# Attention scores turned round: queries on the partitions, softmax along the rows, probabilities transposed on TensorE

**Profiler page.** One profiled execution on the slowest core, in us unless ns is written; L12 is line 12 of the kernel. 1 busy time (PEld: TensorE's weight loads), 2 busy tenths in 40 slices (PEclk: granted clock), 3 DMA queues, 4 the chain that ended last, 5 costly groups with the idle time before them and its releaser, 6 DMA issues.

```text
span 169.9 us, 2687 instructions; the slowest of 8 cores (167.6 to 169.9 us)
## 1 busy us (share of the span) xinstructions
PE 141.3 (83%) x986; PEld 99.4 (58%) x986; DVE 113.0 (66%) x189; ACT 77.3 (45%) x152; POOL 89.6 (53%) x78
## 2 busy tenths in 40 slices
PE   0899797897999998999999987589999849769930
PEld 0458786795865554564564555367777637448810
DVE  6866458624455359825935949824999899993970
ACT  3364312237394152664778694921634880200210
POOL 5272000040818845738699898960975298840230
PEclk9999999659999999999999999858999996969996
DMA  3556599900002400000000000000000002031022
GB/s 72 176 166 145 175 265 281 267 12 0 0 0 67 125 0 2 0 4 0 0 0 4 2 0 0 4 0 0 2 4 0 0 2 104 23 123 62 4 98 98
DMA packets 3571, 9.71 MB, mean 57 GB/s; under 512 B 480, under 2 KB 480, under 8 KB 3552
## 3 DMA queue, kind: packets, MB, share of 16 engines
q1 hardware_dynamic: 2272, 5.25, 10.8%
q0 software_dynamic: 1280, 4.23, 8.0%
HBM read 7.38 MB, written 2.10 MB: 56 GB/s over the span
## 4 chain that ended last, share of the span: by engine, by line
PE 53%; DVE 31%; issue 5%; DMA 3%; POOL 2%; ACT 2%; POOLq 0%; DVEq 0%; ACTq 0%
PE pair L1306 9%; DVE neg_max_short L1591 8%; DVE bank L1610 8%; DVE weights_then_rows L1646 7%; PE pair L1238 7%; PE bank L1277 7%; PE pair L1324 7%; PE bank L1216 5%; PE pair L1266 4%; PE pair L1216 4%; DMA xg<-x_rows,token_at 3%; PE bank L1293 3%; PE bank L1338 2%; PE pair L1226 2%; DVE bank L1613 2%
## 5 line engine op out<-in xcount | busy, mean ns | idle before, releaser
L1764 POOL TENSOR_TENSOR prob_sum_short<-prob_sum_short,prob_short 128x768 f32<-128x768 f32 (+1 forms) x23 | 33.7, 1467 | 31.8 <-ACT prob_short L1440 29.8
L1591 DVE TENSOR_REDUCE neg_max_short<-pair 128x2 f32<-128x576 f32 x40 | 29.9, 756 | 18.8 <-PE pair L1238 18.6
L1440 ACT ACTIVATE prob_short<-pair,tail 128x768 f32<-128x768 f32 (+1 forms) x40 | 28.7, 739 | 29.5 <-PE pair L1266 29.3
L1646 DVE SCALAR_TENSOR_TENSOR weights_then_rows<-xg,weights_then_rows 128x512 f32<-128x512 f32 x28 | 29.3, 1072 | 0.4
L1266 PE MATMUL pair<-q_parts_short 64*128 64x384 f32 (+1 forms) x240 | 25.5, 321 | 2.2 <-ACT prob_short L1440 1.6
L1277 PE MATMUL bank<-prob_short,v_short 128*64 128x384 f32 (+1 forms) x160 | 24.6, 421 | 0.0
L1764 POOL TENSOR_TENSOR prob_sum_short<-prob_short 128x768 f32<-128x768 f32 (+1 forms) x8 | 11.8, 1472 | 22.3 <-ACT prob_short L1440 22.3
L1266 PEld LDWEIGHTS pair<-q_parts_short 64*128 64x128 f32 x240 | 19.0, 193 | 7.5 <-issue 4.7
L1238 PE MATMUL pair<-q_parts_short 64*128 64x288 f32 x80 | 15.4, 398 | 7.1 <-DVE neg_max_short L1591 5.3
L1238 PEld LDWEIGHTS pair<-q_parts_short 64*128 64x128 f32 x80 | 7.7, 193 | 18.8 <-DVE neg_max_short L1591 12.3
L1610 DVE RECIPROCAL bank<-bank 128x384 f32<-128x384 f32 (+1 forms) x8 | 15.7, 1964 | 3.5 <-PE bank L1293 3.4
(11 more groups left out here) (125 smaller groups left out, 241.1 us busy)
## 6 DMA issues: line engine op xcount, KB each, us to landing
x_by_channel<-x SPq DMA_DIRECT2D x2, 1024.0 KB, 8.5
weights_then_rows<-wqT SPq DMA_DIRECT2D x1, 1024.0 KB, 6.9
weights_then_rows<-woT SPq DMA_DIRECT2D x1, 1024.0 KB, 13.3
wo_by_row<-wo SPq DMA_DIRECT2D x1, 1024.0 KB, 15.5
xg<-x_rows,token_at POOLq DMA_INDIRECT x8, 3.7
out<-weights_then_rows,token_at POOLq DMA_INDIRECT x8, 2.7
mask<-maskT SPq DMA_DIRECT2D x1, 4.0 KB, 1.8
```

Source lines behind the costliest of these rows:

```text
L1440: taken(nc.scalar.activation(r.prob[:, step % PROBS, :, 0:nq], s[:, :, 0:nq], ACT.Exp, bias=m.tail[:, i:i + 1], scale=SCALE), ("S", u, i))
L1591: taken(nc.vector.tensor_reduce(r.neg_max[:, u % 2, a, :, i - tiles_of(u)[0]], s[:, :, 0:HALF], AX.X, ALU.max, negate=True), ("M", u, i, a))
L1646: ins = nc.vector.scalar_tensor_tensor(y, m.xg[:, j, tap:tap + D], m.xg[:, j, PAD + D + tap:PAD + D + tap + 1], y, ALU.mult, ALU.add)
L1764: nc.gpsimd.tensor_tensor(total, first, r.prob[:, step % PROBS, :, 0:nq], ALU.add).then_inc(m.summed, 1)
```

**Old kernel.**

| | before |
|---|---|
| time, median of 3 (lowest to highest) | 172.55 us (171.38 to 173.67) |
| profiled execution: its own time, span of its slowest core | 172.01 us, 169.9 us |
| TensorE busy | 141.3 us (83%) |
| VectorE busy | 113.0 us (66%) |
| ScalarE busy | 77.3 us (45%) |
| GpSimd busy | 89.6 us (53%) |
| chain that ended last | TensorE 53%, VectorE 31%, issue 5%, DMA 3%, GpSimd 2%, ScalarE 2% |

**Reference program.**

```python
# x: (8, 512, 1024), cond: (8, 1024) of 0 and 1 (about half are 1); Wq, Wo: (512, 512)
xt = transpose(x, (0, 2, 1)); q = xt @ Wq.T
qh = q.reshape(B, T, 8, 64).transpose(0, 2, 1, 3)
scores = 64 ** -0.5 * einsum('bhqd,bhkd->bhqk', qh, qh)
logits = (scores * cmask + (1 - cmask) * -1e30) * rmask      # mask of keys, then of queries
ctx = einsum('bhqk,bhkd->bhqd', softmax(logits), qh)
x = x + transpose(ctx_merged @ Wo.T, (0, 2, 1))
x = x + causal_depthwise_conv(x, w=cond, taps=8)             # over the 512 channels, one row of taps for each token
```

**Change tried.** A unit is now a pair of heads for one tile of 128 queries: 16 units for tiles 0 to 3 (tile by tile, four pairs each) and 4 units for the half tile, in which the two heads stand together on the 128 partitions. Scores have queries on the partitions and 576 keys along the row, in one pair of banks for each head, so that a unit of two heads takes all four banks of scores. VectorE adds the mask of keys, scales and finds the row's extremum in one instruction, ScalarE exponentiates a row and sums it, and TensorE transposes the probabilities (four full tiles for each head, and the fifth half tile at the start of the next unit), which ScalarE (head 0) and VectorE (head 1) copy to SBUF for the product with the values. The reciprocal is taken of one number for each row and is widened, transposed and multiplied in. The separate maxima, the shift product, the sums on GpSimd and the products for the denominators are gone. The diagonals of valid tokens are made later, and tokens are transposed with the identity. The output projection of a tile follows its four units.

```diff
+        for n in range(UNITS):      # Order: 20 units; joint(n) is n >= 16
+            row = [(("S", n), (0, 1, 2, 3) if not joint(n) else (2 * (n % 2), 2 * (n % 2) + 1))]
+            if n:
+                row += self._probabilities(n - 1)[:1] + between.get(n, []) + self._probabilities(n - 1)[1:]
+                row += [(("R", n - 1), (O_BANK,))] + beside.get(n, []) + [(("O", n - 1), (O_BANK,))]
+            else:
+                row += beside.get(n, [])
+            row += behind.get(n, [])
...
+        between = {1: [(("Q", 2, 0), (N_BANK,))], 2: [(("Q", 3, 0), (N_BANK,))], 3: [(("V", 3, 0), (N_BANK,))]}
+        beside = {0: [(("Q", 1, 1), (O_BANK,)), (("V", 0, 0), (N_BANK,)), (("V", 0, 1), (4,))],
+                  1: [(("Q", 2, 1), (4,))],
+                  2: [(("Q", 3, 1), (4,))],
+                  3: [(("V", 3, 1), (4,))],
+                  4: [(("MEAN",), (N_BANK,))],
+                  5: [(("MB",), (N_BANK,))],
+                  6: [(("W", 0), (N_BANK,))],
+                  8: [(("C", 0), (N_BANK,))],
+                  10: [(("W", 1), (N_BANK,))],
+                  13: [(("W", 2), (N_BANK,))],
+                  15: [(("C", 2), (N_BANK,))],
+                  17: [(("W", 3), (N_BANK,))]}
+        behind = {1: [(("V", 1, 0), (N_BANK,)), (("V", 1, 1), (5,))],
+                  2: [(("V", 2, 0), (N_BANK,)), (("V", 2, 1), (5,))],
+                  3: [(("F",), (N_BANK,))]}
...
+    def turn(out, rows):
+        return nc.tensor.matmul(out, rows, m.ident[:], start=True, stop=True, is_transpose=True)
...
+    def scores(n):
+        t, p = unit(n)
+        taken(("Q", p, 1))
+        claim(("S", n))             # waits for the exponentials of unit n - 1
+        if n:
+            wait(pe, m.fifth_taken, n - 2)
+            turn_fifth(n - 1)
...
+        for term, (own, other) in enumerate(((1, 1), (1, 0), (0, 1))):
+            for a in range(2):
+                keys = slice(a * HALF, (a + 1) * HALF)
...
+                    for hh in range(2):
+                        rows = slice(hh * DK, (hh + 1) * DK)
+                        last = nc.tensor.matmul(m.pairs[hh][:, a, 0:HALF], r.q_parts[rows, p, own, t * P:(t + 1) * P],
+                                                r.q_parts[rows, p, other, keys], **flags)
+        made(last, ("S", n))
+    def turn_probabilities(key):
+        kind, n = key
+        s = claim(key)
+        hh = 1 if kind == "PV" else 0
+        pe.wait_ge(m.exps, exps_to(n) if joint(n) or hh else exps_to(n) - 1)
+        for i in range(NT - 1):
+            last = turn(s[:, i * P:(i + 1) * P], r.prob[:, n % 2, hh, i * P:(i + 1) * P])
+        made(last, key)
+    def context(n):
+        t, p = unit(n)
+        s = claim(("O", n))
+        if t == 0:
+            taken(("V", p, 1))
+        taken(("PA", n))
+        if not joint(n):
+            taken(("PV", n))
+        pe.wait_ge(m.fifth_taken, n + 1)
+        for i in range(NT):
+            rows = slice(0, P if i < NT - 1 else DK)
             for hh in range(2):
...
+                    probs, out = r.turned[rows, hh, i * P:(i + 1) * P], s[hh * DK:(hh + 1) * DK, 0:P]
+                last = nc.tensor.matmul(out, r.v[rows, p, i * P + hh * DK:i * P + (hh + 1) * DK], probs,
+                                        start=i == 0, stop=i == NT - 1)
+        made(last, ("O", n))
...
+    def probabilities(n):           # ScalarE
+        for hh in range(1 if joint(n) else 2):
+            act.wait_ge(m.maxima_taken, exps_to(n) if joint(n) else exps_to(n) - 1 + hh)
+            s = m.pairs[order.pair(n) + hh]
+            nc.scalar.activation(r.prob[:, n % 2, hh, :].rearrange("p (a k) -> p a k", a=2), s[:, :, 0:HALF], ACT.Exp,
+                                 bias=r.neg_max[:, n % 2, hh:hh + 1], scale=-1.0,
+                                 accum_out=r.sums[:, n % 2, hh:hh + 1]).then_inc(m.exps, 1)
+            if n and hh == 0:
+                copy_fifth(n - 1)
+    for n in range(UNITS):
+        if n > 1:
+            high_of_context(n - 2)
+        probabilities(n)
+        for key in order.units[n]:
+            work(key)               # among them PA of unit n - 1: copied to r.turned
...
+    def maxima(n, hh):              # VectorE
+        dve.wait_ge(m.made["S"], n + 1)
+        s = m.pairs[order.pair(n) + hh][:, :, 0:HALF]
+        nc.vector.tensor_tensor_reduce(s, s, r.mask_row[:].rearrange("p (a k) -> p a k", a=2), -SCALE, BIG, ALU.add,
+                                       ALU.min, r.neg_max[:, n % 2, hh:hh + 1]).then_inc(m.maxima_taken, 1)
+    for n in range(UNITS):
+        if n > 1:
+            normalise(n - 2)
+        maxima(n, 0)
+        if n > 1:
+            low_of_context(n - 2)
+        if not joint(n):
+            maxima(n, 1)
+        for key in order.units[n]:
+            work(key)               # PV of unit n - 1, R, sums of W
...
+        conv_to(CONV_BY[n])
+        invert(n)
```

More of the change, by code:

```diff
@@ L403, in setup_vector @@
     nc.vector.memset(f32(r.q_parts[:, :, :, SHORT:WIDE]), 0.0).then_inc(m.blanked, 1)
[L404 to L409, removed]
+    nc.vector.memset(f32(r.last_queries[:]), 0.0).then_inc(m.blanked, 1)
     dve.wait_ge(m.iotas, 1)
@@ L1039, in gpsimd_program, with unit, joint, exps_to @@
     pool.wait_ge(m.stored, 16 * TT)
[L1042 to L1056, removed]
+def unit(n):
+    return divmod(n, PAIRS)
+def joint(n):
+    return n >= (NT - 1) * PAIRS
+def exps_to(n):
+    return 2 * (n + 1) if not joint(n) else 2 * (NT - 1) * PAIRS + n + 1 - (NT - 1) * PAIRS
 class Order:
@@ L1071, in __init__ @@
[L1071 to L1108, removed]
@@ new lines, in __init__ @@
+        behind = {1: [(("V", 1, 0), (N_BANK,)), (("V", 1, 1), (5,))],
+                  2: [(("V", 2, 0), (N_BANK,)), (("V", 2, 1), (5,))],
+                  3: [(("F",), (N_BANK,))]}
+        self.units, self.side = [], []
+        for key, regions in self.opening:
+            self._add(key, regions)
+        for n in range(UNITS):
[6 more added lines that the diff above has]
+            row += behind.get(n, [])
+            for key, regions in row:
+                self._add(key, regions)
+            self.units.append([key for key, _ in row])
+            self.side.append([key for key, _ in between.get(n, []) + beside.get(n, []) + behind.get(n, [])])
@@ new lines, in __init__, with _probabilities, pair @@
+        n = UNITS - 1
+        for key, regions in [(("W", NT - 1), (N_BANK,))] + self._probabilities(n) + \
+                [(("R", n), (O_BANK,)), (("O", n), (O_BANK,)), (("C", NT - 1), (0,))]:
+            self._add(key, regions)
+        self.opening = [key for key, _ in self.opening]
+    def _probabilities(self, n):
+        if joint(n):
+            return [(("PA", n), (X_PAIR + n % 2,))]
+        return [(("PA", n), (X_PAIR,)), (("PV", n), (X_PAIR + 1,))]
+    def pair(self, n):
+        return n % 2 if joint(n) else 0
@@ L1127, in maxima @@
[L1127 to L1141, removed]
+        return exps_to(key[1]) if key[0] == "S" else self.index[key] + 1
 def short_memory(nc, m):
@@ L1228, in values @@
         made(last, ("V", p, a))
-    def maxima(u, i, a):
-        p = u % PAIRS
-        s = claim_pair(("M", u, i, a))
-        pe.wait_ge(m.q_high, order.done(("Q", p, 0 if a == 0 and (i + 1) * P <= HALF else 1)))
-        pe.wait_ge(m.blanked, 3)
-        for hh in range(2):
-            high = r.q_parts[hh * DK:(hh + 1) * DK, p, 1, :]
-            last = nc.tensor.matmul(s[:, hh, 0:HALF], high[:, i * P:(i + 1) * P], high[:, a * HALF:(a + 1) * HALF],
-                                    start=True, stop=True)
-        made(last, ("M", u, i, a))
@@ L1269, in context @@
-    def context(u, i):
-        p, (q0, q1) = u % PAIRS, queries_of(u)
-        if i == 0:
-            claim(("O", u))
-            if u < PAIRS:
-                taken(("V", p, 1))
-        taken(("S", u, i))
-        for hh in range(2):
-            last = nc.tensor.matmul(m.banks[O_BANK][hh * DK:(hh + 1) * DK, 0:q1 - q0],
-                                    r.v[:, p, i * P + hh * DK:i * P + (hh + 1) * DK],
-                                    r.prob[:, (u * NT + i) % PROBS, hh, 0:q1 - q0], start=i == 0, stop=i == NT - 1)
-        last.then_inc(m.contexts, 1)
@@ new lines, in turn_probabilities, with turn_fifth @@
+    def turn_probabilities(key):
[6 more added lines that the diff above has]
+        made(last, key)
+    def turn_fifth(n):
+        pe.wait_ge(m.exps, exps_to(n))
+        for hh in range(1 if joint(n) else 2):
+            last = turn(m.pairs[order.pair(n + 1)][0:DK, hh, FIFTH:BANK], r.prob[:, n % 2, hh, (NT - 1) * P:SHORT])
+        return last
@@ L1355, in work @@
             project(*key[1:])
-        elif key[0] == "M":
-            maxima(*key[1:])
         elif key[0] == "V":
             values(*key[1:])
-        elif key[0] == "SH":
-            shift(key[1])
+        elif key[0] == "S":
+            scores(key[1])
+        elif key[0] in ("PA", "PV"):
+            turn_probabilities(key)
+        elif key[0] == "R":
```

(174 more changed lines are left out.)

310 lines of the change are left out of this document (92 added, 218 removed).

**Estimate beforehand.** Attention was taken to be bound by a serial ring through TensorE, VectorE and ScalarE: first scores near 24 us, units 110 and 19, end 14, giving 167; 8 for side work and 2 beyond the span made 177 us, 163 to 190.

**Outcome.** The changed kernel took 205.69 us in the median (200.11 to 206.41) against 172.06 us for the kernel before on the same chip, where 177 us, or 163 to 190, had been forecast.

A forecast was written before the change was run, and what follows sets the result against it.

The forecast's parts named there:

- direction: Time of the whole kernel: chance 0.54 for slower, 0.22 for within 2%, 0.24 for faster.
- TensorE's work stays about level, so the order decides: TensorE over the whole kernel: dropped products against some 190 added transpositions of 0.12 to 0.15 us, about level by columns.
- A ring: Attention unit: next scores wait for both exponentials, context for ScalarE's copy behind them; 6.9 us, joint about 4.8.
- Side work mostly fits into TensorE's 2.5 us of idle time in each ring, about 8 us more: Projections, values, means, output, convolution beside units: mostly fit, except in units 1, 2, 4, 8, 15, 17; about 8 us.
- Twenty rings from the first scores to the last context: Attention from first scores near 24 us: 16 two-head units, 110 us, and the joint ones, 19 us.
- A lower clock would add to it: TensorE's idle stretches: a lower granted clock there would add to the 177 us; no size given.
- the tail: From the last context to the end: 14 us, half of it the copy and stores that took 7 us before.
- The kernel before is paced by TensorE: Attention in the kernel before: TensorE busy for 83% of the span and pacing it.
- the 175 us forecast for it: Span of the changed kernel: 167 us and about 8 us of side work, without the 2 us by which time exceeds span.

**Why the prediction was wrong.**

The forecast was 177 us, a little slower; 200 us and more were measured. Its direction and its mechanism were right, one term and two omissions were not.

**The main cause of the slowdown** is that attention became one chain that passes through TensorE, VectorE and ScalarE one step after another, unit after unit, and that TensorE waits in it. The scores of a unit fill all four score banks, so the next scores wait for both exponentials; the context product waits for a copy that ScalarE makes behind them. TensorE is idle for 43.7 to 46.8 us on the eight cores of the changed kernel against 27.3 to 29.1 in the kernel before. Its work did not grow by more than 2%: weighted by the granted clock its busy time is 132.2 to 134.7 us against 132.0 to 133.5. On a core at a clock of 0.960, with small products put into its waits and these subtracted, it is busy for 140 us against 141.3 in the kernel before. Its waits are then 48 us against 28.6, and this difference of 19 us is the whole of the 18 us by which that core is slower than the kernel before. That the chain sets the pace was shown by cutting it without touching TensorE: half the keys left out of the extremum and the exponentials took 0.78 us off a plain unit (one with nothing beside it) of 6.08 us and 16 us off the median span of a die's cores, 13 between cores of equal clock. The same cut in the kernel before took 8 us, 5.3 at equal clock. That kernel works on two sets of score banks with the maxima made ahead.

**The second cause** is the clock of TensorE that those waits bring, some 6 us of 28. With the waits filled by small products the granted clock rose from 0.90 to 0.95 and the median span of a die's cores fell from 196.5 to 190.1 us. In the changed kernel the clock falls from 2.4 to 1.2 GHz after such waits. In the chain of waits of one of its cores (start us, length, what) the context product, 1.39 us at a granted clock of 1.00, takes 2.49 us at 0.53 at the end of a plain unit, after waits of 1.9, 2.3 and 1.9 us in this unit and the two before it; the convolution's first part takes 3.65 us, also at 0.53, instead of about 2.1 behind its late start:

```profile
86.60 2.80 issue
89.40 3.65 PE bank L1308 x8
...
110.59 1.39 PE bank L1277 x20
...
116.60 2.49 PE bank L1277 x20
```

The Trainium skill says in "TensorE: Matmul & The Clock Gate", section "HAM oscillation — how this bites in real kernels", that waits inside a loop (there for DMA) let TensorE's clock be throttled again, so that the work after each starts cold; the trace agrees in the four lines above, 2.49 us against 1.39.

Ahead of each wait in a plain unit TensorE runs nothing but transpositions, 1.4 us of them before the 1.9 us of the wait that ends at 116.60. Whether transpositions do less than other products to hold the clock was not tested; the small products that raised it were ordinary ones.

Point by point:

- *TensorE's work stays about level, so the order decides.* Right, by the busy times above.
- *A ring, from one claim of the score banks to the next, of 6.9 us per two-head unit and 4.8 per joint one.* The mechanism was right in each step, the size too high: 6.08 and 4.44 us. Twelve score products took 1.01 us, not 1.5, the two exponentials with their sums 1.55, not 1.86, the copies 0.75, not 1.0; the context product took more, 1.46, not 1.1. This alone would have made the kernel 14 us faster than forecast.
- *Side work mostly fits into TensorE's 2.5 us of idle time in each ring, about 8 us more.* **This is the step that failed.** On the core with the highest clock the units with something beside them, from the second context on, were longer than plain ones by 33 us in sum; at full clock, with the waits filled, by 26. The idle time (1.9 us, not 2.5) was counted as free for any work, but it lies at the unit's end, and side work brings waits of its own: the convolution of tile 0 stood 2.8 us for taps that ScalarE spreads behind its exponentials, its second part came behind the context and so wholly on the chain (2.1 us), the projection of tile 1 stood 2.3 us for the bank that ScalarE had still to empty. With most of the side products of units 6 to 17 left out, between two cores of equal clock (0.91), TensorE's busy time fell by 14.4 us and the span by 10.0: only some 4 us had been free, and TensorE's idle time did not shrink (48.1 us against 43.7).
- *Twenty rings from the first scores to the last context.* A unit's context comes one ring behind its scores, so there are 21: from the first scores to the end of the first context 12.4 us passed, two rings. One of 6 us was left out.
- *A lower clock would add to it.* Named and given no price: the 6 us above, and part of the tail, 16.5 us on that core from the last context's end, instead of 14, with its clock at 0.74.
- *The kernel before is paced by TensorE.* Half right: with its maxima and exponentials cut to half it became 8 us faster, so VectorE and ScalarE set part of its pace as well.

On the core with the highest clock these steps add up to the measured span. From the 175 us forecast for it, the first scores came 2 us earlier and the rings took 14 less; side work took 25 more, the ring left out 6, a plain unit at the lower clock 1, and the tail 2.5. That makes 193.5; 193.7 us were measured. The 14 us that the rings were priced too high hid more than half of the miss on side work.

Order alone moves the plain units, but not yet the end. With ScalarE's and VectorE's copies put ahead of the exponentials, all work kept, a plain unit fell to 5.13 us and the median span of a die's cores by 5 (by 4 between cores of equal clock). With the context product one unit later plain units fell to 4.2 to 5.8 us and that span by under 2 (by nothing at equal clock), because the units with side work took the rest back in new waits for banks and taps. How much of the 19 us of waits is the bare chain and how much is waits of side work was not separated, and whether an order exists in which all of them go stays open.

**What to carry to other kernels.**

Where a unit of work takes all the banks of its kind, price it as a chain: add up every engine's step from one claim of the banks to the next, and compare that with the busiest engine's own time for a unit; the larger one is the unit. Do not book the busy engine's idle time as room for side work before looking at what that side work itself waits for: its operands and its bank may be released by a queue that stands behind the same chain. Work saved on an engine that is off the chain bought nothing here (47 us of GpSimd).

**What was not expected of the hardware.**

- Twelve score products of 288 columns on 64 rows, two heads side by side, took 1.01 us, 84 ns each, where a lone pair had taken 0.24 us in the chain of the kernel before. How much of the difference is the start of a lone pair was not measured.
- An activation that also sums its row shows a second instruction of 0.19 us, as forecast from a row; VectorE's extremum shows one too, of 0.14 us, half of it seen in the chain.
- Waits of about 2 us, one in each unit, were followed in some units by TensorE at 1.2 GHz for the next 2 to 4 us (granted 0.53 from 116.60 to 119.09 us, 0.57 from 82.63 to 86.60 on one core). Which of them bring it down differed between cores of one execution (mean granted clock 0.87 to 0.91), where the kernel before stayed at 0.93 to 0.94 on all eight.
